# A decoder on one core: one chain of roots for both norms, the softmax sums spread in two halves

**Trace summary.** One profiled execution on the slowest core, in us unless ns is written; L12 is line 12 of the kernel. 1 busy time (PEld: TensorE's weight loads), 2 busy tenths in 40 slices (PEclk: granted clock), 3 DMA queues, 4 the chain that ended last, 5 costly groups with the idle time before them and its releaser, 6 DMA issues. The chain is left out here.

```text
span 3557.7 us, 73973 instructions
## 1 busy us (share of the span) xinstructions
PE 3153.5 (89%) x28528; PEld 2054.0 (58%) x28528; DVE 2779.0 (78%) x4938; ACT 2160.8 (61%) x3288; POOL 1736.4 (49%) x1676
## 2 busy tenths in 40 slices
PE   4788898888898888888885889699999999999998
PEld 2455555555555555555553556466666666666665
DVE  4777778777777778877755798898888888888867
ACT  3566666565666666665662767566666666666665
POOL 3354544444444545444443553574444444444475
PEclk8899999999999999999997899799999999999999
DMA  4323333333433333432322222100000000000001
GB/s 121 84 71 60 81 80 80 67 69 66 90 78 68 72 63 90 85 67 67 68 55 65 63 78 67 65 25 26 1 26 23 4 26 1 26 1 26 1 13 36
DMA packets 263086, 191.98 MB, mean 54 GB/s; under 512 B 158448, under 2 KB 234480, under 8 KB 260592
## 3 DMA queue, kind: packets, MB, share of 16 engines
q1 hardware_dynamic: 262736, 187.24, 22.0%
HBM read 49.35 MB, written 8.39 MB: 16 GB/s over the span
## 5 line engine op out<-in xcount | busy, mean ns | idle before, releaser
L2861 POOL TENSOR_TENSOR e_hT<-e_h,e_hT 128x512 f16<-128x512 f32 x512 | 614.5, 1202 | 600.0 <-ACT e_hT L2610 576.9
L1227 DVE TENSOR_REDUCE mx<-maxima_pair 128x4 f16<-128x1024 f32 (+1 forms) x384 | 468.9, 1221 | 194.4 <-PE maxima_pair L747 194.3
L2604 ACT ACTIVATE e_h<-e_h,e_b 128x512 f32<-128x512 f32 x512 | 365.4, 714 | 415.5 <-DVE e_h L2690 415.5
L93 PE MATMUL bank<-xT,w_half 128*128 128x512 f16 x2400 | 571.7, 386 | 51.0 <-ACT hT L994 26.0
L1348 POOL TENSOR_SCALAR_AFFINE_SELECT PR<-PR 128x512 f32<-128x512 f32 (+1 forms) x384 | 308.3, 803 | 621.1 <-ACT PR L1010 621.0
L1010 ACT ACTIVATE PR<-scores_pair 128x1024 f32<-128x1024 f32 x384 | 391.6, 1020 | 314.8 <-PE scores_pair L759 314.5
L93 PE MATMUL bank<-w_half,hT 128*128 128x256 f16 x3072 | 391.0, 289 | 56.8 <-DVE hT L1139 56.8
L93 PEld LDWEIGHTS bank<-xT,w_half 128*128 128x128 f16 x2400 | 219.9, 99 | 336.5 <-issue 54.7
L2548 PE MATMUL bank<-VS,e_hT 128*128 128x256 f16 x3072 | 389.0, 273 | 5.9 <-DVE VS L2653 4.6
L2548 PE MATMUL bank<-e_w,e_hT 128*128 128x256 f16 x3072 | 388.7, 273 | 4.5 <-POOL e_hT L2861 4.3
L93 PEld LDWEIGHTS bank<-w_half,hT 128*128 128x128 f16 x3072 | 308.9, 104 | 125.5 <-issue 70.6
(11 more groups left out here) (218 smaller groups left out, 6186.5 us busy)
## 6 DMA issues: line engine op xcount, KB each, us to landing
QS<-QK SPq DMA_DIRECT2D x240, 128.0 KB, 2.1
KS<-QK SPq DMA_DIRECT2D x192, 128.0 KB, 2.1
On<-OTs SPq DMA_DIRECT2D x128, 128.0 KB
OTs<-inverse SPq DMA_DIRECT2D x32, 512.0 KB, 7.5
PR<-in_expert_weights SPq DMA_DIRECT2D x16, 1024.0 KB, 5.0
stage<-in_weights SPq DMA_DIRECT2D x48, 256.0 KB, 3.3
xT<-in_x SPq DMA_DIRECT2D x8, 512.0 KB, 4.2
xT_f<-xT SPq DMA_DIRECT2D x8, 512.0 KB, 3.8
```

The lines of the kernel that those rows point to most:

```text
L93: last = pe.matmul(out, stat(a, k), mov(b, k), start=(k == 0 and n == 0), stop=(k == tiles - 1 and n == 2))
L1227: dve.tensor_reduce(out, src, AX.X, ALU.max, negate=True).then_inc(mx_in.sem, 1)
L2604: act.activation(h32[r % 2][:, j, :], h32[r % 2][:, j, :], ACT.Gelu, bias=b1[:, e, m:m + 1], scale=1.0 / WS)\
L2861: pool.tensor_tensor(hT[r % 2][1][:, f, part], h32[r % 2][:, j, :], hT[r % 2][0][:, f, part], ALU.subtract)\
```

**Timings so far.**

| what | value |
|---|---|
| median of 3 runs | 3563.95 us |
| profiled execution, its own time | 3559.41 us |
| span of its trace | 3557.7 us |
| TensorE (PE) matmuls busy | 3153.5 us, 89% |
| VectorE (DVE) busy | 2779.0 us, 78% |
| ScalarE (ACT) busy | 2160.8 us, 61% |
| GpSimd (POOL) busy | 1736.4 us, 49% |
| granted clock, mean | 0.966 |
| 1000 to 1600 us: PE busy, granted clock | 524.65 of 600.00 us, 0.98 |
| one body by the trace (start of the outputs' product, 1032.92 to 1090.36 us) | 57.4 us |

**Task.**

```python
for i in range(L):                                             # L = 4
    xn = layer_norm(x, ln1_w[i], ln1_b[i])
    x = x + mha(xn, mask, in_proj_w[i], in_proj_b[i], out_proj_w[i], out_proj_b[i])
    xn = layer_norm(x, ln2_w[i], ln2_b[i])
    h = jax.nn.gelu(xn @ ffn1_w[i].T + ffn1_b[i], approximate=False)
    x = x + (h @ ffn2_w[i].T + ffn2_b[i])
return layer_norm(x, final_w, final_b)
# layer_norm: (x - mu) * rsqrt(var + 1e-5) * w + b;  mha: softmax(q k / 4 + mask) v, 16 heads
```

**Patch.** The two norms share one set of buffers and one chain of roots: the statistics of the first norm (group n+2) are taken between two maxima in the middle of the body, its variances go as four more columns through the chain of the second norm (group n-1), and only its scaling stays near the place where it was. GpSimd's halves of the normed tiles move from the start of the next body to the end of this one. The reciprocal, the joining and the spreading of the sums come in two halves; the first is done within the body, and the spreading of the second is issued behind the transposition of the next columns.

```diff
@@ -385,7 +385,11 @@
 
     z16 = [[buf.rearrange("p k n -> p (k n)").bitcast(F16)[:, h * KD * GT:(h + 1) * KD * GT]
             .rearrange("p (k t n) -> p k t n", k=KD, t=TT) for h in range(2)] for buf in shared["xT32"]]
-    norm_buf = [NormBuffers(sb, f"norm{i + 1}", shared["dve_gate"]) for i in range(2)]
+    norm_stats = sb("norm_stats", [P, 2 * TT, 6], F32)
+    norm_mean_var = sb("norm_mean_var", [P, 2 * TT, 2], F32)
+    norm_var, norm_square, norm_slope = (sb(f"norm_{name}", [P, 2 * TT], F32) for name in ("var", "square", "slope"))
+    norm_half = sb("norm_half", [P, 2 * TT], mybir.dt.int32)
+    norm_root = [sb(f"norm_root{i}", [P, 2 * TT], F32) for i in range(2)]
     QK = shared["QK"]
     qk32 = shared["qk32"]
     mx, mrow, PR, OTs, On, oT = (shared[k] for k in ("mx", "mrow", "PR", "OTs", "On", "oT"))
@@ -421,12 +425,12 @@
     past = sig("past", ST * C)
 
     apart = [sig(f"apart{i}", 2 * C // 2, 16) for i in range(2)]
-    divided, spread = sig("divided", 2), sig("spread", 2, 16)
+    divided, spread = sig("divided", 3), [sig(f"spread{i}", 2, 16) for i in range(2)]
     oh, ol = sig("oh", 1), sig("ol", 1)
     vo_ps, rows_ready = sig("vo_ps", 1), sig("rows_ready", 1)
     OP_ps, xo = sig("OP_ps", 2), sig("xo", 2)
     xb1, xb2 = sig("xb1", 1), sig("xb2", 1)
-    ln2_steps, z2 = sig("ln2_steps", NORM_STEPS), sig("z2", TT)
+    z2 = sig("z2", TT)
     H_ps, h_f, h_h = sig("H_ps", KF), sig("h_f", KF), sig("h_h", KF)
 
     h_l = [sig(f"h_l{i}", KF // 2) for i in range(2)]
@@ -574,19 +578,24 @@
             if c == 0:
                 sp.wait_ge(ol.sem, ol.after(n - 1))
                 sp.wait_ge(oh.sem, oh.after(n - 1))
+            if c == 2:
+                sp.wait_ge(spread[1].sem, spread[1].after(n - 1))
             sp.dma_start(inverse_split[4 * C * c:4 * C * (c + 1), :], OTs[1:P:P // C, c % 2, :])\
               .then_inc(apart[c % 2].sem, 16)
             sp.dma_start(rows_at[P // C * c:P // C * (c + 1), :, :], OTs[0:P:2, c % 2, :]).then_inc(apart[c % 2].sem, 16)
 
-        def join_sums(n):
-
-            sp.wait_ge(divided.sem, divided.after(n, 1))
-            sp.dma_start(inverse_rows, inverse_split).then_inc(spread.sem, 16)
-
-        def spread_sums(n):
-
-            sp.wait_ge(spread.sem, spread.after(n, 1))
-            sp.dma_start(sums_at, inverse_rows.unsqueeze(1).to_broadcast([H, HD, GT])).then_inc(spread.sem, 16)
+        def join_sums(n, i):
+
+            sp.wait_ge(divided.sem, divided.after(n, i + 1))
+            sp.dma_start(inverse_rows[H // 2 * i:H // 2 * (i + 1), :], inverse_split[P // 4 * i:P // 4 * (i + 1), :])\
+              .then_inc(spread[i].sem, 16)
+
+        def spread_sums(n, i):
+
+            sp.wait_ge(spread[i].sem, spread[i].after(n, 1))
+            sp.dma_start(sums_at[P // 2 * i:P // 2 * (i + 1), :, :],
+                         inverse_rows[H // 2 * i:H // 2 * (i + 1), :].unsqueeze(1).to_broadcast([H // 2, HD, GT]))\
+              .then_inc(spread[i].sem, 16)
 
         def raw(l, chunks):
 
@@ -621,13 +630,13 @@
                 sp.dma_start(KS[3:P:4, :, :], dram["key_rows"]).then_inc(s_rows, 16)
                 sp.dma_start(x[:, TT:, :], xd[:, TT:]).then_inc(s_x, 16)
             if back:
-                join_sums(n - 1)
+                join_sums(n - 1, 1)
             if front:
                 maximum(n, 1)
-            if back:
-                spread_sums(n - 1)
             if ahead:
                 turn_normed(0, n + 1, ((V_ps, n), (QK_ps, n)))
+            if back:
+                spread_sums(n - 1, 1)
             if front:
                 maximum(n, 2)
             if ahead:
@@ -647,8 +656,12 @@
                 turn_normed(1, n - 1, ((H_ps, n - 2),))
             if ahead:
                 heads_high(n + 1, 1)
+            if front:
+                join_sums(n, 0)
+            if ahead:
                 heads_low(n + 1, 1)
             if front:
+                spread_sums(n, 0)
                 take_apart(n, 2)
             if swap == 2:
                 raw(l, range(2 * NRAW - 1, 2 * NRAW))
@@ -1156,11 +1169,56 @@
             dve.tensor_tensor(f1bias[:, :], O[:, 0:KF], cols[:, l, COL["f1b"]:COL["f1b"] + KF], ALU.add)\
                .then_inc(fb_ready.sem, 1)
 
-        def norm1(n, g):
-
+        steps = [0]
+
+        def stats(g, first, tiles):
+
+            part_from_wait(dve, shared["dve_gate"])
+            for t in tiles:
+                dve.bn_stats(norm_stats[:, first + t, :], x[:, bass.ds(g * TT + t, 1), :]).then_inc(ln_steps, 1)
+            steps[0] += len(tiles)
+
+        def root(lo, hi):
+
+            dve.wait_ge(ln_steps, steps[0])
+            part_from_wait(dve, shared["dve_gate"])
+            for t in range(lo, hi):
+                dve.bn_aggr(norm_mean_var[:, t, :], norm_stats[:, t, :]).then_inc(ln_steps, 1)
+            k = steps[0] + hi - lo
+            var, half, square, slope = (b[:, lo:hi] for b in (norm_var, norm_half, norm_square, norm_slope))
+            dve.wait_ge(ln_steps, k)
+            dve.tensor_scalar(var, norm_mean_var[:, lo:hi, 1], EPS, None, ALU.add).then_inc(ln_steps, 1)
+            dve.wait_ge(ln_steps, k + 1)
+            dve.tensor_scalar(half, var.bitcast(mybir.dt.int32), 1, None, ALU.logical_shift_right).then_inc(ln_steps, 1)
+            dve.wait_ge(ln_steps, k + 2)
+            dve.tensor_scalar(norm_root[0][:, lo:hi].bitcast(mybir.dt.int32), half, -1.0, float(0x5F3759DF),
+                              ALU.mult, ALU.add).then_inc(ln_steps, 1)
+            k += 3
+            for i in range(NEWTON):
+                y, new = norm_root[i % 2][:, lo:hi], norm_root[(i + 1) % 2][:, lo:hi]
+                dve.wait_ge(ln_steps, k)
+                dve.tensor_tensor(square, y, y, ALU.mult).then_inc(ln_steps, 1)
+                dve.wait_ge(ln_steps, k + 1)
+                dve.scalar_tensor_tensor(slope, square, -0.5, var, ALU.mult, ALU.mult).then_inc(ln_steps, 1)
+                dve.wait_ge(ln_steps, k + 2)
+                dve.scalar_tensor_tensor(new, slope, 1.5, y, ALU.add, ALU.mult).then_inc(ln_steps, 1)
+                k += 3
+            steps[0] = k
+
+        def scaled(i, g, first, done):
+
+            dve.wait_ge(ln_steps, steps[0])
+            for t in range(TT):
+                at = first + t
+                dve.tensor_scalar(z[i][:, t:t + 1, :], x[:, bass.ds(g * TT + t, 1), :], norm_mean_var[:, at, 0:1],
+                                  norm_root[NEWTON % 2][:, at:at + 1], ALU.subtract, ALU.mult).then_inc(done.sem, 1)
+
+        def norm1_stats(g):
+            stats(g, TT, range(TT))
+
+        def norm1_scaled(n, g):
             dve.wait_ge(zl[0].sem, zl[0].after(n - 1))
-            layer_norm(dve, lambda t: x[:, bass.ds(g * TT + t, 1), :], lambda t: z[0][:, t:t + 1, :], norm_buf[0],
-                       ln1_steps.sem, lambda k: ln1_steps.after(n, k), z1.sem)
+            scaled(0, g, TT, z1)
 
         def normed_low(n):
 
@@ -1168,15 +1226,17 @@
             dve.tensor_tensor(z16[1][1], z[1].rearrange("p t (k n) -> p k t n", k=KD), z16[1][0], ALU.subtract)\
                .then_inc(zl[1].sem, 1)
 
-        def sums_inverted(n):
+        def sums_inverted(n, i):
 
             for s in apart:
+                dve.wait_ge(s.sem, s.after(n, 2 * i + 2))
+            part = inverse_split[P // 4 * i:P // 4 * (i + 1), :]
+            dve.reciprocal(part, part).then_inc(divided.sem, 1)
+
+        def outputs(n):
+
+            for s in spread:
                 dve.wait_ge(s.sem, s.after(n))
-            dve.reciprocal(inverse_split, inverse_split).then_inc(divided.sem, 1)
-
-        def outputs(n):
-
-            dve.wait_ge(spread.sem, spread.after(n))
             dve.tensor_tensor(rows_at, rows_at, sums_at, ALU.mult).then_inc(divided.sem, 1)
 
         def attended(kind, n, g, k):
@@ -1205,15 +1265,11 @@
 
         def norm2_stats(n, g, k):
             dve.wait_ge(xo.sem, xo.after(n - 1, k + 1))
-            norm_stats(dve, lambda t: x[:, bass.ds(g * TT + t, 1), :], norm_buf[1], ln2_steps.sem, range(2 * k, 2 * k + 2))
-
-        def norm2_root(n, g):
-            norm_root(dve, norm_buf[1], ln2_steps.sem, lambda k: ln2_steps.after(n - 1, k))
+            stats(g, 0, range(2 * k, 2 * k + 2))
 
         def norm2_scaled(n, g):
             dve.wait_ge(zh[1].sem, zh[1].after(n - 2))
-            norm_scale(dve, lambda t: x[:, bass.ds(g * TT + t, 1), :], lambda t: z[1][:, t:t + 1, :], norm_buf[1],
-                       ln2_steps.sem, lambda k: ln2_steps.after(n - 1, k), z2.sem)
+            scaled(1, g, 0, z2)
 
         def maxima(n, c, s):
             dve.wait_ge(M_ps.sem, M_ps.after(n, ST * c + s + 1))
@@ -1228,9 +1284,12 @@
 
         def body(kind, n, g, swap, l, ahead, front, back, tail):
 
+            first = ahead and not (kind is STEADY and isinstance(n, int) and n + 2 >= L * NG)
             if kind is PRE:
                 dve.wait_ge(s_x_first, 16)
-                norm1(0, 0)
+                norm1_stats(0)
+                root(TT, 2 * TT)
```

(31 more changed lines are left out.)

**Effect.** New time over old: 1.0387, so slower.

The changed kernel takes 3699.72 us (median of 4 runs, 3696.22 to 3700.36) against 3563.21 us before (median of 4 runs, one more than in the table before): a ratio of 1.0387, 95% interval 1.0368 to 1.0407. The change costs 136.5 us; spread evenly, that would be some 4.3 us in each of the 32 bodies.

The account below looks back on a forecast made before the run. TensorE was taken as the bound, busy 524.65 of 600 us. Gains of 2.1 us per body, less about 0.4 and 0.3, left about 1.4 us in 29 bodies, 41 us: 3523 us, range 3490 to 3556.

Parts of the forecast that it names:

- One chain of roots instead of two gains about 41 us: Joining the first norm's chain to the second's leaves about 1.4 us per body, 41 us in 29 bodies.
- the 0.4 us per body that was forecast: Four more aggregations (0.38 us) before the maximum TensorE waits longest for lengthen that stop by about 0.4 us.
- the sum: TensorE's stops expected to go: low halves 28.4, transposed maxima 12.2, most of transposed columns' 10.8; 51.4 us in 24 bodies.
- The low halves of the hidden layer come earlier: In VectorE's order, low halves follow the GELUs some 2 us earlier; TensorE's 28.4 us wait in 24 bodies nearly goes.
- The product of outputs waits another 0.3 us for the spread sums: At the product of outputs, already waiting 1.46 us for the spread sums, another 0.3 us per body may be lost.
- The rival, 3605 us by a second half that lands behind the transposition 1.6 us late: Second half of sums lands 1.6 us later, delaying VectorE's next maximum and TensorE every body; about 3605 us; slower: chance 0.12.

**Why the prediction was wrong.**

The main cause: half of the sums took nearly as long to spread as the whole, and the halves held up the queue. A half was spread from 8 rows at 49 GB/s, where the whole ran at 98 GB/s, and the second half was issued behind a transposition that waits for TensorE. So the way of the softmax sums from the last attention product to the product of outputs grew from 16.3 to 19.9 us per body, and TensorE's next maxima stand behind that product in VectorE's order. With the halves spread from 16 rows and the second one ahead of the transposition, the kernel took 3521.40 us instead of 3699.72.

One plain body of each kernel, in us (from the end of the last attention product to the start of the last reciprocal; from the issue of the last spreading to the start of the outputs' product; the whole way), beside the time; "ahead" and "behind" say where the last spreading stands to the transposition:

| kernel | to the reciprocal | spreading | whole way | time |
|---|---|---|---|---|
| chain joined, halves from 16 rows, spreading ahead | 5.6 | at most 5.0 | 14.2 | 3521.40 |
| chain joined, one piece, ahead | 4.1 | 7.6 | 14.7 | 3536.71 |
| before: two chains, one piece, ahead | 5.8 | 7.6 | 16.3 | 3563 |
| chain joined, halves from 16 rows, behind | 5.1 | 4.6 | 16.9 | 3598.20 |
| chain joined, halves from 8 rows, ahead | 7.3 | 8.5 | 18.8 | 3678.28 |
| chain joined, one piece, behind | 4.1 | 7.3 | 19.6 | 3699.15 |
| two chains, halves from 8 rows, behind | 6.6 | 7.2 | 19.9 | 3699.30 |
| the change: chain joined, halves from 8 rows, behind | 6.9 | 7.2 | 19.9 | 3699.72 |

The times stand in the order of the way's length; the last three cannot be told apart. Medians of the whole way over 18 to 21 bodies of each kernel are, in the table's order, 14.3, 15.6, 16.5, 17.0, 18.8, 19.8, 20.0 and 19.6 us. From the first kernel to the last, 178.3 us for 5.65 us are 31.6 us for each us of the way (33.8 by the medians), where there are 32 bodies.

The prediction's steps, one by one:

- **One chain of roots instead of two gains about 41 us: right in kind, over-sized.** With the chain joined and the sums left in one piece the kernel took 3536.71 us, 26 us less than before. Between 400 and 1800 us, some 24 bodies, TensorE's stops for the low halves of the hidden layer and for the transposed maxima went from 28.4 and 12.2 us to none, and that for the transposed columns from 10.8 to 4.4 us; the stops for VectorE's maxima, behind the longer chain, grew by the 0.4 us per body that was forecast. In all TensorE stood 37.5 us less, close to the sum, though a stop that the sum did not have, for ScalarE's GELUs, grew by 0.4 us per body. But 13.2 us came back as slower matmuls (mean granted clock 0.961 instead of 0.966), which the sum did not have either.
- **The low halves of the hidden layer come earlier: false in the whole change.** It took for granted that the reciprocal, which stands in front of the low halves in VectorE's order, does not wait itself. VectorE now waits at the second one 7.4 us per body for the last pieces of the outputs (4.3 us with the chain joined and the sums in one piece). TensorE's wait for the low halves rose to 35.0 us in 23 bodies from 28.4 us in 24.
- **The product of outputs waits another 0.3 us for the spread sums: the step that failed.** The prediction gave no working for this term. The wait grew from about 1.4 to 3.8 us per body, and the whole way by 3.5 us: 1.2 us in the reciprocal's start, 2.7 us from there to the issue of the spreading (5.7 us instead of 3.0), less 0.35 us in the spreading itself. Half the bytes took 7.20 us against 7.55 us for the whole, at 49 GB/s and a DMA share of 0.45 against 98 GB/s and 0.92.
- **The rival, 3605 us by a second half that lands behind the transposition 1.6 us late: the right mechanism, less than half its size.** With the chain joined and the sums in one piece, the order alone moved the time from 3536.71 to 3699.15 us: the queue stands at the transposition until TensorE has the values, and the spreading behind it can't leave. In the kernel before, the values ended at 681.09 us, the two transpositions take 2.64 us to issue, and the product started at 687.59 us; to be only 1.6 us late a half would have to land within some 5.4 us of its issue (an estimate from these numbers). It took 7.20 us, which by the same estimate makes it 3.4 us late; the whole way grew by 3.5 us.
- **What the first half does in the body was not in the sum at all.** It is issued just ahead of the third and fourth quarters of the outputs, and the issue of the third quarter's outputs behind it takes 4.11 us (0.59 us where no spreading stands there), so the last pieces are issued 3.2 us after the last attention product instead of 0.7 us. With the second spreading put back ahead of the transposition, the halves from 8 rows still cost 142 us over the joined chain with one piece; in the table's bodies the last reciprocal came 3.2 us later, and the second spreading took 0.9 us longer.

Why halves are as slow as the whole is shown by one edit: each half's eight rows written twice, so that its spreading has 16 source rows, with the same bytes to spread and the same order (one more small DMA per half). A half then ran at 98 GB/s with a share of 0.92 and took 4.60 us, and the kernel 3598.20 us. The packet records of the traces show the same: in stretches in which a spreading ran alone, at most 8 packets of 2 KB were in flight with 8 rows, and 16 with 16 rows as with the whole, and a packet took 0.30 to 0.31 us in all three. The Trainium skill, "DMA: Bandwidth & Descriptors", section "Why a DMA increments its semaphore by 16 and not by 1", has a rule by which a DMA runs on the largest number of engines, at most 16, that divides the outermost dimensions (those of size 1 left out) of both its sides; by that rule 8 source rows give 8 engines. The trace agrees: a DMA share of 0.45 with 8 rows, 0.92 with 16.

With 16 rows and the order put back too, the kernel took 3521.40 us, faster than before. So eight source rows and the place behind the transposition were the whole loss of the halves. That halves are better than one piece is not shown: 3521.40 us is 15 us below the joined chain with the sums in one piece, but the two ran on different chips, and the intervals of their ratios to the kernel before overlap (0.9871 to 0.9910 and 0.9898 to 0.9938).

The two costs, the first half's and that of the order, do not add up, since they overlap: behind the transposition the queue stands until TensorE's values are done (in one plain body of the changed kernel they ended at 665.50 us, and the transposition was issued at 665.54), and the time that the late reciprocal lost passes in that same wait.

Of the 140.5 us between the spans of the changed kernel and the one before, 85.4 us are TensorE standing and 55.1 us slower matmuls. In the same body TensorE stopped 4.09 us for the maximum behind the product of outputs; the granted clock fell to 0.50 (1.2 GHz), and the next 12 matmuls of 512 columns took 4.60 us. TensorE's timeline of the changed kernel:

```profile
677.84 0.61 PE L756 MATMUL maxima_pair<-KS,QS 63*128 63x128 f16 x8 [4.09 <-DVE mx L1283]
678.24 0.64 PE L760 MATMUL maxima_pair<-ident_b,mask_q 64*128 64x256 bf16 x4
678.81 4.60 PE L93 MATMUL bank<-xT,w_half 128*128 128x512 f16 x12
```

In the kernel before it stopped 0.70 us there, and the same 12 matmuls took 2.75 us:

```profile
690.00 0.40 PE L743 MATMUL maxima_pair<-KS,QS 63*128 63x128 f16 x8 [0.70 <-DVE mx L1227]
...
691.19 2.75 PE L93 MATMUL bank<-xT,w_half 128*128 128x512 f16 x12 [0.57 <-DMA xT<-xT]
```

The clock of 0.50 stands in the stretches from 676 to 680 us, the first of them in the middle of the stop. How the 55 us divide over the body's stops was not measured.

**What to carry to other kernels.**

Before a transfer is cut in two to start earlier, look at what its halves keep of its rate: here a half ran at half the rate, and so each half cost nearly the time of the whole. In a queue worked in order, a DMA put behind one that waits for an engine inherits that wait; count its delay from the event that the queue waits for, not from the length of the DMA ahead of it. A shorter chain on one engine is worth what the next wait in that engine's order leaves of it: here a chain of 6.9 us went, and 4.3 us per body came back as VectorE's wait for the last pieces of the outputs.

**What the hardware showed that was not expected.**

- A DMA issue itself can stand: the same issue of 128 KB took 0.59 us with no spreading ahead of it, 1.81 us behind one of 256 KB from 16 rows, and 4.11 us behind one of 256 KB from 8 rows.
- The pair of transpositions took 2.64 us to issue ahead of the second spreading, and 7.49 us right behind it where the halves had 8 rows. Right behind the spreading of the whole, in the kernel before, it took 7.07 us.
- The scaling of four tiles took VectorE 1.38 us in its old place and 2.93 us in its new one (1079.11 us), where GpSimd was busy in the whole stretch from 1080 to 1084 us. Whether GpSimd is the reason was not measured.
